# Expert routing by pairs of batches inside the expert units, and a reordered attention head

## The chip, the cores and the metric

One core of one Trainium2 chip runs the whole kernel. The time is the device time of one launch in microseconds (us), less is better. The times are the median of three runs.

## The reference

```python
# x: 4 batches (B) x 1024 tokens (T) x 256 (C); 8 experts (E), hidden size 1024 (H), 16 heads
def ffn(x, gate_w, w1, w2):
    cap = 2 * T // E                                        # 256 tokens for each expert and batch
    probs = softmax(x @ gate_w, axis=-1)
    top_p, top_idx = top_k(transpose(probs, (0, 2, 1)), cap)  # each expert picks its tokens
    xin = take(x, top_idx)
    h = gelu(einsum('BElC,ECH->BElH', xin, w1))
    y = einsum('BElH,EHC->BElC', h, w2) * top_p[..., None]
    return zeros_like(x).at[b_idx, top_idx].add(y)

x = x + 0.5 * ffn(layernorm(x), gate_w, w1, w2)
x = x + attention(layernorm(x), W1, b1, Wp, bp)            # 16 heads of 16, causal
x = x + 0.5 * ffn(layernorm(x), gate_w, w1, w2)
```

## The kernel before

Five stages follow one another, each in a block of its own that all engines leave together: norm and gate, experts, attention, and experts again (attention also makes the second gate). An experts block first finds, for all 4 batches and 8 experts at once, the threshold that leaves 256 tokens, by 15 rounds of three trial thresholds: VectorE (DVE) compares, TensorE (PE) counts, DVE decides. Then 16 units follow, one expert with one pair of batches each: GpSimd (POOL) gathers 512 rows, PE transposes them and multiplies up (8 steps), ScalarE (ACT) does the Gelu, DVE splits the result into a high and a low part, and PE multiplies down, one unit later; DVE scales and POOL adds the rows to the output by indirect DMA. Every product is three fp32r products of high and low parts. The list of tokens of a unit comes from one-hot compares on DVE and matmuls with one column on PE. Attention's head normalises one batch, splits weights, makes the first queries and keys and takes all row maxima of the first group of heads before its first scores.

Of the kernel before, what the change touches and what calls it, by code (L numbers as in the profile page):

```python
# [15 lines left out]
P = 128  # L16
# [89 lines left out]
class Gate(Moments):  # L106
# [5 lines left out]
    def __init__(self, s, sb, sem, turn, score, tag, like=None):  # L112
        super().__init__(s, sb, sem, tag)
        self.turn, self.score = turn, score
        self.row = sb(f"row{tag}", [P, s.TT, s.ROW], F32)
# [117 lines left out]
def gate_softmax_back(g, dve, chain, nth, prob, b):  # L233

    s = g.s
    dve.wait_ge(g.ex_ready, nth + 1)
    chain.did(dve.tensor_reduce(g.tot[:], g.ex[:], AX.X, ALU.add))
    chain.settle()
    chain.did(dve.reciprocal(g.inv[:], g.tot[:]))
    chain.settle()  # L240
    chain.did(dve.tensor_tensor(g.row[:, :, s.C:s.ROW], g.ex[:],
                                g.inv[:].unsqueeze(2).to_broadcast([P, s.TT, s.E]), ALU.mult))
    chain.settle()
    dve.tensor_copy(prob[:, ds(b * s.TT * s.E, s.TT * s.E)].rearrange("p (t e) -> p t e", t=s.TT),
                    g.row[:, :, s.C:s.ROW]).then_inc(g.prob_ready, 1)
# [16 lines left out]
def norm_block(nc, s, c, x, table, acc, prob):  # L262

    with ExitStack() as ctx:
# [4 lines left out]
        for b in range(s.B):  # L269
            gates.append(Gate(s, sb, c.sem, ps(f"turn_n{b}", [P, 1, BANK]), ps(f"score_n{b}", [P, 2 * P]), f"_n{b}",  # L270
                              like=gates[0] if gates else None))
# [7 lines left out]
        def _(sp):  # L279
# [43 lines left out]
        def _(dve):  # L323
# [14 lines left out]
            for b, g in batches:  # L338
                gate_softmax_back(g, dve, chains[b], 0, prob, b)

# [5 lines left out]
class Constants:  # L346
    def __init__(self, nc, ctx, s, gate_w):
# [8 lines left out]
        self.slot = sb("slot", [P, s.CAP], F16)  # L356
# [16 lines left out]
    def patterns(self, s, sb):  # L373

        self.slot_i = sb("slot_i", [P, s.CAP], I32)
# [17 lines left out]
def make_more_constants(nc, c, s, pool):  # L393
# [13 lines left out]
    pool.iota(c.slot_i[:], pattern=[[1, s.CAP]], base=1, channel_multiplier=0).then_inc(c.made, 1)  # L407
# [17 lines left out]
class Route:  # L425

    def __init__(self, nc, s, c, sb, sem, count, run, lists, prob, index):
        self.nc, self.s, self.c, self.prob, self.index = nc, s, c, prob, index
        B, E, TT, BE = s.B, s.E, s.TT, s.BE
        self.thr = sb("thr", [P, BE], I32)
        self.base = sb("base", [P, 3, BE], I32)
        self.trial = sb("trial", [P, 3, BE], I32)
        self.kept = sb("kept", [P, 3, BE], F32)  # L440
        self.add = sb("add", [P, BE], I32)
        self.tries = sb("tries", [P, 3, B, TT, E], BF16)
        self.over = sb("over", [P, B, TT, E], BF16)
        self.equal = sb("equal", [P, B, TT, E], BF16)
        self.need = sb("need", [P, BE], F32)
        self.fits = sb("fits", [P, B, TT, E], BF16)
        self.taken = sb("taken", [P, B, TT, E], BF16)
        self.rank = sb("rank", [P, E, B, TT], F32)
        self.hot = sb("hot", [P, 2, TT, s.CAP], F16)

        self.count, self.run, self.lists = count, run, lists
# [4 lines left out]
def route_search(r, dve):  # L456

    s, c = r.s, r.c
    B, TT, E = s.B, s.TT, s.E
    pv = r.prob[:].rearrange("p (b t e) -> p b t e", b=B, t=TT)  # L460

    def spread(v):

        return v.rearrange("p (b e) -> p b e", b=B).unsqueeze(2).to_broadcast([P, B, TT, E])

    def compare():

        for m in range(3):
            dve.tensor_tensor(r.tries[:, m], pv, spread(r.trial[:, m, :].bitcast(F32)), ALU.is_ge).then_inc(r.tried, 1)  # L469

    def prepare(n):

        steps = c.digit_i[:].rearrange("p d m -> p (d m)")[:, ds(3 * n, 3)]
        chain.did(dve.tensor_tensor(r.base[:], r.thr[:].unsqueeze(1).to_broadcast([P, 3, s.BE]),  # L474
                                    steps.unsqueeze(2).to_broadcast([P, 3, s.BE]), ALU.bitwise_or))

    def propose():
        chain.did(dve.tensor_tensor(r.trial[:], r.base[:], r.add[:].unsqueeze(1).to_broadcast([P, 3, s.BE]), ALU.bitwise_or))  # L478
        chain.settle()

    chain = Chain(dve, r.dve)
# [3 lines left out]
    prepare(0)  # L485
    chain.settle()
    propose()
    compare()
    prepare(1)
    ahead, STEPS = chain.n, 5  # L490
    with dve.Fori(0, DIGITS // TOGETHER) as i:
        for n in (TOGETHER * i + k for k in range(TOGETHER)):
            chain = Chain(dve, r.dve, ahead + STEPS * n)

            dve.wait_ge(r.counted, n + 1)
            chain.did(dve.tensor_scalar(r.kept[:], r.count, float(s.CAP), c.digit_f[:, ds(n, 1)], ALU.is_ge, ALU.mult))  # L496
            chain.settle()
            with r.nc.allow_low_precision(reason="sums of at most three equal powers of two, exact"):
                chain.did(dve.tensor_reduce(r.add[:], r.kept[:].rearrange("p m k -> p k m"), AX.X, ALU.add))  # L499
            chain.settle()  # L500

            propose()
            compare()

            chain.did(dve.tensor_tensor(r.thr[:], r.thr[:], r.add[:], ALU.bitwise_or))
            chain.settle()
            prepare(n + 2)
            assert chain.n == STEPS
    chain = Chain(dve, r.dve, ahead + STEPS * DIGITS)
    chain.settle()  # L510
    dve.wait_ge(r.tried, 3 * (DIGITS + 1))
    dve.tensor_tensor(r.over[:], pv, spread(r.thr[:].bitcast(F32)), ALU.is_gt)
    dve.tensor_tensor(r.equal[:], pv, spread(r.thr[:].bitcast(F32)), ALU.is_equal).then_inc(r.tried, 1)
    dve.wait_ge(r.counted, DIGITS + 1)
    chain.did(dve.tensor_scalar(r.need[:], r.count[:, 0, :], -1.0, float(s.CAP), ALU.mult, ALU.add))
    chain.settle()
    chain.did(dve.tensor_tensor(r.fits[:], r.run.rearrange("p t (b e) -> p b t e", b=B), spread(r.need[:]), ALU.is_le))
# [4 lines left out]
    dve.wait_ge(r.counted, DIGITS + 2)  # L522
    chain.did(dve.tensor_tensor(r.rank[:].rearrange("p e b t -> p b t e"),
                                r.run.rearrange("p t (b e) -> p b t e", b=B), r.fits[:], ALU.mult))
# [3 lines left out]
def route_count(r, pe):  # L528

    s, c = r.s, r.c  # L530

    def totals(out, mask):

        for t in range(s.TT):
            last = pe.matmul(out, c.ones[:], mask(t), start=(t == 0), stop=(t == s.TT - 1))
        return last

    def running(mask):

        for t in range(s.TT):  # L540
            for before in range(t):
                pe.matmul(r.run[:, t, :], c.ones[:], mask[:, :, before, :], start=(before == 0), stop=False)
            last = pe.matmul(r.run[:, t, :], c.upto[:], mask[:, :, t, :], start=(t == 0), stop=True)
        return last

    with pe.Fori(0, DIGITS // TOGETHER) as i:
        for n in (TOGETHER * i + k for k in range(TOGETHER)):
            for m in range(3):
                pe.wait_ge(r.tried, 3 * n + m + 1)
                last = totals(r.count[:, m, :], lambda t: r.tries[:, m, :, t, :])  # L550
            last.then_inc(r.counted, 1)
    pe.wait_ge(r.tried, 3 * (DIGITS + 1) + 1)
    totals(r.count[:, 0, :], lambda t: r.over[:, :, t, :])
    running(r.equal).then_inc(r.counted, 1)
    pe.wait_ge(r.tried, 3 * (DIGITS + 1) + 2)
    running(r.fits).then_inc(r.counted, 1)


def route_hot(r, dve, u, first, last):

    s = r.s
    for n in range(first, last):
        ins = dve.tensor_scalar(r.hot[:, n // s.TT, n % s.TT, :], r.c.slot[:],  # L563
                                r.rank[:].rearrange("p e b t -> p (e b t)")[:, ds(2 * s.TT * u + n, 1)], None, ALU.is_equal)
    if last == 2 * s.TT:
        ins.then_inc(r.hot_ready, 1)


def route_list(r, pe, u, first=False):

    s = r.s
    if not first:
        pe.wait_ge(r.index_ready, u)
    pe.wait_ge(r.hot_ready, u + 1)
    for b in range(2):
        for h in range(s.SH):
            for t in range(s.TT):
                last = pe.matmul(r.lists[:, b * s.SH + h:b * s.SH + h + 1], r.hot[:, b, t, h * P:(h + 1) * P],  # L578
                                 r.c.tok[:, t:t + 1], start=(t == 0), stop=(t == s.TT - 1))
# [3 lines left out]
def route_index(r, dve, u, half):  # L583
# [3 lines left out]
    first = r.c.first[:].rearrange("p b h -> p (b h)")[:, half * s.Q:(half + 1) * s.Q]  # L587
    dve.tensor_tensor(r.index[:, ds(u * s.Q, s.Q)], r.lists, first, ALU.add).then_inc(r.index_ready, 1)

def experts_block(nc, s, c, w1, w2, table, acc, prob, index, tag):

# [1027 lines left out]
```

## Time and profile before

| what | before |
|---|---|
| time, median of three (lowest to highest) | 1831.97 us (1829.35 to 1834.77) |
| the profiled execution: its time, its span | 1833.78 us, 1832.0 us |
| PE, DVE, ACT, POOL busy | 83%, 68%, 35%, 28% of the span |
| first experts block, 132 to 520 us: PE busy, DVE busy | 385.79 and 263.59 of 388 us |
| attention's head, 520 to 620 us: PE busy, mean granted clock | 39.20 of 100 us, 0.60 |
| attention behind it, 620 to 1340 us: PE, DVE busy | 638.82 and 524.94 of 720 us |
| second experts block, 1465 to 1832 us: PE busy | 357.35 of 367 us |
| one indirect scatter-add (L736) on POOL, mean of 64 | 1604 ns |
| one compare of all probabilities with one trial (L469), mean | 421 ns |
| eight normalising operations of the gate (L163, 1345.39 us) | 2.67 us |

The rows of the page give busy time by engine; a line of the timeline gives start, duration, engine, source line, the operation and, in brackets, the idle time of that engine just before it and what ended it. The granted clock is the share of full TensorE clock.

### The profile page before, as it was taken

What the parts mean: (1) busy time and instruction counts of PE and PEld (TensorE: products, weight loads), DVE (VectorE), ACT (ScalarE), POOL (GpSimd) and SP (SyncE); (2) the same over time, 40 slices, a digit from 0 to 9 for tenths busy, and PEclk for the clock granted to TensorE, in tenths of its full rate; (3) what the DMA queues carried; (4) which work ended last, traced back from release to release, by engine and by line L of the source; (5) the groups of instructions that cost most, each with busy time, mean ns of one, the idle gap of its engine ahead of it and who ended that gap; (6) DMA issues with size and microseconds to landing.
All of it is one profiled execution on the core that took longest, in us unless ns stands there. A gap on an engine that the chain in (4) does not pass through costs nothing. (4 is left out here: it accounts for less than half of the span.)

```text
span 1832.0 us, 31576 instructions
## 1 busy us (share of the span) xinstructions
PE 1523.9 (83%) x10976; PEld 1106.2 (60%) x10976; DVE 1250.5 (68%) x3664; ACT 636.0 (35%) x1092; POOL 507.1 (28%) x457
## 2 busy tenths in 40 slices
PE   4239999999933889898998889988843799999997
PEld 2238999999933434453445444543332699999997
DVE  6667667777533778778777877776358677676763
ACT  2113333333201155544454445434610333333321
POOL 2023445444341012111211121112100344444443
PEclk9559999999976588998799879986965899999999
DMA  5423443343232243342334233423020243443322
GB/s 184 144 73 82 87 88 74 84 93 69 33 72 60 60 101 77 78 86 86 80 72 81 92 81 68 81 65 69 2 96 22 89 94 89 87 88 75 82 47 29
DMA packets 84990, 142.87 MB, mean 78 GB/s; under 512 B 10816, under 2 KB 69056, under 8 KB 81728
## 3 DMA queue, kind: packets, MB, share of 16 engines
q1 hardware_dynamic: 60096, 106.72, 22.0%
q0 software_dynamic: 24768, 34.62, 11.3%
q8 instruction: 61, 1.00, 0.2%
q14 instruction: 65, 0.53, 0.1%
HBM read 94.64 MB, written 50.59 MB: 79 GB/s over the span
## 5 line engine op out<-in xcount | busy, mean ns | idle before, releaser
L1466 ACT ACTIVATE expo_a<-bankB_a 128x1024 f32<-128x1024 f32 (+3 forms) x384 | 299.2, 811 | 305.9 <-PE bankB_a L1400 303.4
L842 ACT ACTIVATE act_f<-up 128x512 f32<-128x512 f32 x256 | 153.4, 599 | 474.7 <-PE up L777 464.4
L1383 PE MATMUL bankA_a<-sk_a,sq_a 63*128 63x512 f32 (+3 forms) x768 | 252.3, 464 | 62.3 <-DVE first_top_a L1531 20.3
L795 PE MATMUL down<-w_hi,h_hi 128*128 128x256 f32 x1024 | 289.0, 282 | 2.8 <-DVE h_lo L906 2.8
L795 PE MATMUL down<-w_hi,h_lo 128*128 128x256 f32 x1024 | 289.8, 283 | 0.0
L795 PE MATMUL down<-w_lo,h_hi 128*128 128x256 f32 x1024 | 289.6, 283 | 0.0
L1383 PEld LDWEIGHTS bankA_a<-sk_a,sq_a 63*128 63x128 f32 x768 | 120.4, 209 | 248.2 <-DVE first_top_a L1531 103.7
L899 DVE CAST h_hi<-act_f 128x512 fp32r<-128x512 f32 x256 | 112.0, 438 | 221.4 <-ACT act_f L842 211.7
L1308 POOL TENSOR_SCALAR_AFFINE_SELECT expo_a<-expo_a 128x512 f32<-128x512 f32 x128 | 81.4, 638 | 547.0 <-ACT expo_a L1466 547.0
L777 PE MATMUL up<-xs_hi,w_hi 128*128 128x512 f32 x512 | 209.0, 408 | 4.6 <-DVE xs_lo L867 4.6
L795 PEld LDWEIGHTS down<-w_hi,h_hi 128*128 128x128 f32 x1024 | 195.4, 191 | 14.3 <-DVE h_lo L906 4.1
L1400 PE MATMUL bankB_a<-sq_a,sk_a 64*128 64x512 f32 (+3 forms) x768 | 198.1, 427 | 6.4 <-DMA sq_a<-ntopT_a 3.7
L777 PE MATMUL up<-xs_lo,w_hi 128*128 128x512 f32 x512 | 203.0, 396 | 0.0
L795 PEld LDWEIGHTS down<-w_lo,h_hi 128*128 128x128 f32 x1024 | 195.4, 191 | 9.3
L777 PE MATMUL up<-xs_hi,w_lo 128*128 128x512 f32 x512 | 200.8, 392 | 0.0
L795 PEld LDWEIGHTS down<-w_hi,h_lo 128*128 128x128 f32 x1024 | 195.4, 191 | 0.0
L1416 PE MATMUL bankO_a<-expo_a,val_a 128*32 128x512 f32 (+3 forms) x1536 | 181.5, 548 | 1.7 <-POOL expo_a L1308 1.5
L1531 DVE TENSOR_REDUCE first_top_a<-bankA_a 128x1 f32<-128x512 f32 x256 | 167.2, 685 | 21.3 <-PE bankA_a L1383 19.2
L906 DVE TENSOR_TENSOR h_lo<-act_f,h_hi 128x512 fp32r<-128x512 f32 x256 | 175.7, 686 | 1.1
L727 POOL DMA_INDIRECT rows<-table,slots x128 | 151.4, 1183 | 58.6 <-POOL slots L721 29.4
L1535 DVE CUSTOM_DVE_ANT_0 bankA_a<-bankA_a,later,first_top_a 128x128 f32<-128x128 f32 (+3 forms) x256 | 132.7, 555 | 37.6 <-PE bankA_a L1383 36.5
L736 POOL DMA_INDIRECT x<-y,slots x64 | 102.7, 1604 | 181.5 <-DVE y L891 161.9
(172 smaller groups left out, 2325.1 us busy)
## 6 DMA issues: line engine op xcount, KB each, us to landing
w_in<-in_L_ffn_w_dram SPq DMA_DIRECT2D x32, 1024.0 KB, 6.4
sq_a<-q_rows SPq DMA_DIRECT2D x32, 256.0 KB, 5.3
sk_a<-k_rows SPq DMA_DIRECT2D x32, 256.0 KB, 6.9
table<-row_n SPq DMA_DIRECT2D x4, 1056.0 KB, 8.2
table<-row_a SPq DMA_DIRECT2D x4, 1056.0 KB, 4.9
xin<-in_L_attn_x_dram SPq DMA_DIRECT2D x4, 1024.0 KB, 9.6
xin_a<-x SPq DMA_DIRECT2D x4, 1024.0 KB, 6.6
q_rows<-qk_hi_a SPq DMA_DIRECT2D x16, 256.0 KB
```

Of the source, the lines that this page charges most:

```text
L727: pool.indirect_dma_start(rows[:, k % 2, q, :], None, table, bass.IndirectOffsetOnAxis(lists[:, k % 4, q:q + 1], 0)).then_inc(gathered[k % ...
L777: last = pe.matmul(up[:, j % 2, :], w[:, eb, kc, j * P:(j + 1) * P], x[:, b, kc, :], start=(n == 0), stop=(n == len(terms) - 1))
L795: last = pe.matmul(down[:, q % 2, 0:C], h[:, b, j, q * P:(q + 1) * P], w[:, eb, j, :], start=(n == 0), stop=(n == len(terms) - 1))
L842: up_ring.emptied(act.activation(act_f[:, j % 2, :], up[:, j % 2, :], ACT.Gelu))
L899: dve.tensor_copy(h_hi[:, k % 2, j, :], act_f[:, j % 2, :]).then_inc(h_hi_ready, 1)
L906: act_ring.emptied(dve.tensor_tensor(h_lo[:, k % 2, j, :], act_f[:, j % 2, :], h_hi[:, k % 2, j, :].bitcast(F32), ALU.subtract))
L1383: pe.matmul(bankA[:, k, 0:k1 - k0], sq[rows, g % NS, h % 2, qt * P:(qt + 1) * P], sk[rows, g % NS, h % 2, k0:k1], start=True, stop=True).t ...
L1400: last = pe.matmul(bankB[:, p, x, 0:HALF - cols(i)], sk[rows, g % NS, p, kt * P:(kt + 1) * P], sq[rows, g % NS, p, q0:(half + 1) * HALF], ...
L1416: last = pe.matmul(bankO[32 * h:32 * (h + 1), 0, cols(i):HALF], val[:, kt, v0:v0 + 32], ex[:, i % NX, h, 0:HALF - cols(i)], start=(kt == 0 ...
L1466: ringB.emptied(act.activation(ex[:, i % NX, p:G:2, 0:HALF - cols(i)], bankB[:, p, :, 0:HALF - cols(i)], ACT.Exp, scale=SCALE))
L1531: ringA.emptied(dve.tensor_reduce(before, bankA[:, k, 0:n], AX.X, ALU.max))
L1535: ringA.emptied(dve.tensor_tensor_reduce(bankA[:, k, 0:n], bankA[:, k, 0:n], c.later[:, BANK - n:BANK], 1.0, before if k0 else -3e38, ALU. ...
```

## The change

An experts block searches the thresholds of one pair of batches first (a round has one compare of 384 elements and 8 counting matmuls, where there were three compares of 256 and 24 matmuls), lists and gathers three units of that pair, and starts them; the rounds of the other pair stand inside the steps of the first two units, one round a step. The splitting of expert 0's weights stands inside the first search's rounds. One expert's weights are loaded twice, so there are 9 loads. Lists use 128 slots and two columns of tokens (16 matmuls for 32). Down products are taken in the same unit, one hidden tile for all four output tiles at a time, so that all four outputs of a unit end together. ACT does each Gelu twice (full and rounded), in place of DVE's cast. Nobody waits for the gate's table at the end of norm and attention; the first gather of a pair does. The copy of x to the accumulator is issued behind the first weights. In attention's head, POOL clears the query and key buffers once normalisation is done and not once its factors are known, the transfers of group 5 come behind the first-half maxima of group 4, and group 4's second-half maxima move into the first steps of group 4's own scores.

The diff is cut to its core; of functions that were rewritten only the new lines are shown.

```diff
-            sp.dma_start(acc, x.rearrange("b t c -> (b t) c")).then_inc(c.acc_init, 16)
             for b, g in batches:
                 gate_table(g, sp, 0, table, b)
-            for b, g in batches:
-                sp.wait_ge(g.table_out, 32)
...
+def route_try(r, dve, chain, p):
+    TT, R = r.s.TT, r.R
+    chain.did(dve.tensor_tensor(r.trial[:], r.base[:], r.wide(r.add[:]), ALU.bitwise_or))
+    chain.settle()
+    dve.tensor_tensor(r.tries[:], r.of_pair(p).unsqueeze(1).to_broadcast([P, 3, TT, R]),
+                      r.trial[:].bitcast(F32).unsqueeze(2).to_broadcast([P, 3, TT, R]), ALU.is_ge).then_inc(r.tried, 1)
+def route_base(r, dve, chain, n):
+    chain.did(dve.tensor_tensor(r.base[:], r.wide(r.thr[:]),
+                                r.c.digit_i[:, n, :].unsqueeze(2).to_broadcast([P, 3, r.R]), ALU.bitwise_or))
+def route_open(r, dve, chain, p):
     dve.memset(r.add[:], 0)
     chain.did(dve.memset(r.thr[:], 0))
     chain.settle()
+    route_base(r, dve, chain, 0)
...
+def route_kept(r, dve, chain, p, n):
+    dve.wait_ge(r.counted, r.STAGES * p + n + 1)
+    chain.did(dve.tensor_scalar(r.kept[:], r.count, float(r.s.CAP), r.c.digit_f[:, n:n + 1], ALU.is_ge, ALU.mult))
+def route_add(r, dve, chain):
     chain.settle()
+    with r.nc.allow_low_precision(reason="sums of at most three equal powers of two, exact"):
+        chain.did(dve.tensor_reduce(r.add[:], r.kept[:].rearrange("p m k -> p k m"), AX.X, ALU.add))
+def route_next(r, dve, chain, p, n):
     chain.settle()
+    if n + 1 < DIGITS:
+        route_try(r, dve, chain, p)
+    chain.did(dve.tensor_tensor(r.thr[:], r.thr[:], r.add[:], ALU.bitwise_or))
+    chain.settle()
...
+def route_fill(r, dve, chain, p):
+    dve.wait_ge(r.counted, r.STAGES * p + DIGITS + 1)
+    chain.did(dve.tensor_scalar(r.need[:], r.count[:, 0, :], -1.0, float(r.s.CAP), ALU.mult, ALU.add))
+    chain.settle()
+    chain.did(dve.tensor_tensor(r.fits[:], r.run, r.spread(r.need[:]), ALU.is_le))
     chain.settle()
     chain.did(dve.tensor_tensor(r.taken[:], r.fits[:], r.equal[:], ALU.mult))
     chain.settle()
     dve.tensor_tensor(r.fits[:], r.taken[:], r.over[:], ALU.add).then_inc(r.tried, 1)
+def route_place(r, dve, chain, p):
+    TT, R = r.s.TT, r.R
+    dve.wait_ge(r.counted, r.STAGES * p + DIGITS + 2)
+    chain.did(dve.tensor_tensor(r.rank[:], r.run, r.fits[:], ALU.mult))
     chain.settle()
...
+def route_count(r, pe, p, n):
+    pe.wait_ge(r.tried, r.STAGES * p + n + 1)
+    for t in range(r.s.TT):
+        last = pe.matmul(r.count, r.c.ones[:], r.tries[:, :, t, :], start=(t == 0), stop=(t == r.s.TT - 1))
+    last.then_inc(r.counted, 1)
...
+def route_hot(r, dve, unit, first, last):
+    e, p = unit
+    TT = r.s.TT
     for n in range(first, last):
+        b, t = n // TT, n % TT
+        k = b * r.s.E + e
+        ins = dve.tensor_scalar(r.hot[:, b, t, :], r.c.slot[:], r.place[:, p, t, k:k + 1], None, ALU.is_equal)
+    if last == 2 * TT:
         ins.then_inc(r.hot_ready, 1)
 
+def route_list(r, pe, u, unit):
+    e, p = unit
+    TT = r.s.TT
+    if u:
         pe.wait_ge(r.index_ready, u)
     pe.wait_ge(r.hot_ready, u + 1)
     for b in range(2):
+        k = b * r.s.E + e
+        for t in range(TT):
+            last = pe.matmul(r.lists[:, 2 * b:2 * b + 2], r.hot[:, b, t, :], r.token[:, p, :, t, k],
+                             start=(t == 0), stop=(t == TT - 1))
     last.then_inc(r.listed, 1)
...
+    LOADS = list(range(E)) + [0]
+    SLOT = [0, 1, 0, 0, 1, 0, 1, 0, 1]
+    USES = [(0, 0), (1, 0), (2, 0), (2, 1), (1, 1)] + [(n, p) for n in range(3, E) for p in range(2)] + [(E, 1)]
+    U = len(USES)
+    UNITS = [(LOADS[n], p) for n, p in USES]
+    LAST_USE = [max(u for u in range(U) if USES[u][0] == n) for n in range(len(LOADS))]
+    PIECES = {}
+    for n in range(1, len(LOADS)):
+        before = max([LAST_USE[m] for m in range(n) if SLOT[m] == SLOT[n]], default=-1)
+        first = [u for u in range(U) if USES[u][0] == n][0]
+        if first - before >= 3:
+            steps = [(before + 1, j, w, j) for w, j in [(1, j) for j in range(J)]] + [(before + 2, j, 2, j) for j in range(J)]
+        else:
+            steps = [(first - 1, k // 2, 1 + k // J, k % J) for k in range(2 * J)]
+        for u, j, w, k in steps:
+            PIECES.setdefault((u, j), []).append((n, w, k))
+    EARLY_LIST = 3
+    HOTS, LISTS = {}, {}
+    for v in range(EARLY_LIST, U):
+        if v == EARLY_LIST:
+            u, spans, at = 2, [(0, 8), (8, 16)], 2
+        elif v == EARLY_LIST + 1:
+            u, spans, at = 2, [None] * 3 + [(0, 6), (6, 11), (11, 16)], 7
+        else:
+            u, spans, at = v - 2, [(0, 3), (3, 6), (6, 9), (9, 12), (12, 14), (14, 16)], 7
+        for j, span in enumerate(spans):
+            if span:
+                HOTS[u, j] = (v,) + span
+        LISTS[u, at] = v
+    TURN_AT = {u: 5 for u in range(U - 1)}
+    TURN_AT[EARLY_LIST - 1] = 6
+    DOWNS = [[(1, 6)], [(1, 7)], [], [(0, 0)], [(0, 1)], [(0, 2)], [(0, 3), (0, 4)], [(0, 5)]]
+    ROUNDS = {(n // J, n % J): n for n in range(DIGITS)}
...
+            def gather(u):
+                if u in (0, EARLY_LIST):
+                    for written, value in table_out[UNITS[u][1]]:
+                        pool.wait_ge(written, value)
+                if u >= 4:
+                    pool.wait_ge(added[u % 2], dma_total(u - 4))
                 pool.wait_ge(r.index_ready, u + 1)
+                pool.tensor_copy(lists[:, u % 4, :], index[:, u * Q:(u + 1) * Q]).then_inc(list_ready, 1)
+                if u >= 2:
                     pool.wait_ge(turned, KC * (u - 1))
                     pool.wait_ge(gained, u - 1)
+                hold(list_ready, u + 1)
                 for q in range(Q):
+                    pool.indirect_dma_start(rows[:, u % 2, q, :], None, table,
+                                            bass.IndirectOffsetOnAxis(lists[:, u % 4, q:q + 1], 0)
...
+            def multiply_down(u, j):
+                n = USES[u][0]
+                slot, k = SLOT[n], (J * u + j) % HR
+                pe.wait_ge(w2_ready, J * n + j + 1)
+                pe.wait_ge(h_ready, J * u + j + 1)
+                for q in range(Q):
+                    if j == 0 and u:
+                        pe.wait_ge(drained, Q * (u - 1) + q + 1)
+                    cut = slice(q * P, (q + 1) * P)
+                    terms = ((h_hi, w2_hi), (h_hi, w2_lo), (h_lo, w2_hi))
+                    for m, (h, w) in enumerate(terms):
+                        last = pe.matmul(down[:, q, 0:C], h[:, k, cut], w[:, slot, j, :],
+                                         start=(j == 0 and m == 0), stop=(j == J - 1 and m == len(terms) - 1))
+                    if j == J - 1:
+                        last.then_inc(down_done, 1)
+                if j < J - 1:
+                    last.then_inc(h_used, 1)
+            for n in range(DIGITS):
+                route_count(r, pe, 0, n)
+            route_ties(r, pe, 0)
+            route_rank(r, pe, 0)
+            for v in range(EARLY_LIST):
...
+                    multiply_up(u, j)
+                    if (u, j) in ROUNDS:
+                        route_count(r, pe, 1, ROUNDS[u, j])
+                    if (u, j) == LAST_ROUND:
+                        route_ties(r, pe, 1)
+                    if (u, j) in LISTS:
+                        route_list(r, pe, LISTS[u, j], UNITS[LISTS[u, j]])
+                    if u + 1 < U:
+                        if j == TURN_AT[u]:
+                            turn_rows(u + 1, 0)
+                        if j == TURN_AT[u] + 1:
+                            turn_rows(u + 1, 1)
+                    for before, k in DOWNS[j]:
+                        if u >= before:
+                            multiply_down(u - before, k)
+                    if (u, j) == LAST_ROUND:
+                        route_rank(r, pe, 1)
+            multiply_down(U - 1, J - 2)
+            multiply_down(U - 1, J - 1)
...
+                    weight_hi(0, w, j)
+            rows_hi(0, 0)
+            rows_hi(0, 1)
+            for u in range(U):
+                for j in range(J):
+                    k = J * u + j
+                    act.wait_ge(up_done, k + 1)
+                    if k >= 2:
+                        act.wait_ge(h_ready, k - 1)
+                    act.activation(act_f[:, j % 2, :], up[:, j % 2, :], ACT.Gelu)
+                    wait_hidden_free(k)
+                    up_ring.emptied(act.activation(h_hi[:, k % HR, :], up[:, j % 2, :], ACT.Gelu))
+                    for n, w, m in PIECES.get((u, j), []):
...
+            def hidden_lo(u, j):
+                k = J * u + j
+                up_ring.wait_emptied(dve, k)
+                dve.tensor_tensor(h_lo[:, k % HR, :], act_f[:, j % 2, :], h_hi[:, k % HR, :].bitcast(F32),
+                                  ALU.subtract).then_inc(h_ready, 1)
+            def scale(u):
+                dve.wait_ge(gained, u + 1)
+                if u >= 2:
+                    dve.wait_ge(added[u % 2], dma_total(u - 2))
+                for q in range(Q):
+                    dve.wait_ge(down_done, Q * u + q + 1)
+                    dve.tensor_scalar(y[:, u % 2, q, :], down[:, q, 0:C], gain[:, u % 2, q:q + 1], None,
+                                      ALU.mult).then_inc(drained, 1)
+            route_open(r, dve, chain, 0)
+            for n in range(DIGITS):
+                route_kept(r, dve, chain, 0, n)
+                if FIRST_W1 <= n < FIRST_W1 + J // 2:
+                    weight_lo(0, 1, 2 * (n - FIRST_W1))
+                if FIRST_W2 <= n < FIRST_W2 + J // 2:
+                    weight_lo(0, 2, 2 * (n - FIRST_W2))
+                route_add(r, dve, chain)
+                if FIRST_W1 <= n < FIRST_W1 + J // 2:
+                    weight_lo(0, 1, 2 * (n - FIRST_W1) + 1)
+                if FIRST_W2 <= n < FIRST_W2 + J // 2:
+                    weight_lo(0, 2, 2 * (n - FIRST_W2) + 1)
+                route_next(r, dve, chain, 0, n)
+            route_split(r, dve, 0)
+            route_fill(r, dve, chain, 0)
+            route_place(r, dve, chain, 0)
+            for v in range(EARLY_LIST):
+                route_hot(r, dve, UNITS[v], 0, 2 * s.TT)
+                route_index(r, dve, v, UNITS[v])
+            rows_lo(0, 0)
+            rows_lo(0, 1)
+            gains(0)
+            route_open(r, dve, chain, 1)
+            for u in range(U):
                 for j in range(J):
                 for j in range(J):
+                    pieces = PIECES.get((u, j), [])
+                    n = ROUNDS.get((u, j))
+                    if (u, j) == LAST_ROUND:
+                        route_split(r, dve, 1)
+                    if n is not None:
+                        route_kept(r, dve, chain, 1, n)
+                    for piece_of in pieces[:1]:
+                        weight_lo(*piece_of)
+                    if n is not None:
+                        route_add(r, dve, chain)
+                    hidden_lo(u, j)
+                    if j == 1 and u:
+                        scale(u - 1)
+                    if n is not None:
+                        route_next(r, dve, chain, 1, n)
+                    if (u, j) == LAST_ROUND:
+                        route_fill(r, dve, chain, 1)
+                    if (u, j) == (EARLY_LIST - 1, 0):
+                        route_place(r, dve, chain, 1)
+                    for piece_of in pieces[1:]:
+                        weight_lo(*piece_of)
+                    if (u, j) in HOTS:
+                        v, first, last = HOTS[u, j]
+                        route_hot(r, dve, UNITS[v], first, last)
+                    if (u, j) in LISTS:
+                        route_index(r, dve, LISTS[u, j], UNITS[LISTS[u, j]])
+                    if u + 1 < U:
+                        if j == TURN_AT[u]:
+                            rows_lo(u + 1, 0)
+                        if j == TURN_AT[u] + 1:
+                            rows_lo(u + 1, 1)
+                            gains(u + 1)
+            scale(U - 1)
...
-    SHARES = spread_over(EARLY, SIZES[:3]) + spread_over(LATE, SIZES[3:])
-    assert len(SHARES) == N - 1
+    def of_group(ahead, shares):
+        return [[(ahead,) + m for m in share] for share in shares]
+    SHARES = of_group(1, spread_over(EARLY, SIZES[:3]) + spread_over(LATE, SIZES[3:]))
+    FIRST_SHARES = (of_group(0, spread_over(LATE, SIZES[:3]))
+                    + of_group(1, spread_over(EARLY, SIZES[3:6]) + spread_over(LATE, SIZES[6:])))
+    TOPS = {3: (1, 0), N - 1: (1, 1)}
+    FIRST_TOPS = {2: (0, 1), 6: (1, 0), N - 1: (1, 1)}
+    assert len(SHARES) == len(FIRST_SHARES) == N - 1
     TURNS = [(ch, half) for ch in range(KC) for half in range(2)]
     PAIRS = TT // 2
...
             (4, 8): [("rows",)], (4, 9): ROW, (4, 11): [("gate",)]}
     HEAD = Segment([("load",), ("weights",), ("stats",), ("split",), ("norm",)] + X + [("ready",), ("qk", 4, 0), ("qk", 4, 1), ("spill", 4)]
-                   + [("stack", 4)] + VALUES + [("qk", 5, 0), ("qk", 5, 1), ("spill", 5), ("stack", 5)]
-                   + [("max", 4) + m for m in EARLY] + [("top", 4, 0)] + [("max", 4) + m for m in LATE] + [("top", 4, 1)]
+                   + [("stack", 4)] + VALUES + [("qk", 5, 0), ("qk", 5, 1), ("spill", 5)]
+                   + [("max", 4) + m for m in EARLY] + [("top", 4, 0), ("stack", 5)]
                    + list(once(group(4, first=True), {})))
...
-                        pool.wait_ge(m1.rstd_ready, 1)
+                        pool.wait_ge(an_ready, 1)
                         pool.memset(sk[:].bitcast(F32), 1.0).then_inc(filled, 1)
...
+        with ExitStack() as front:
+            rows = [front.enter_context(nc.sbuf_tensor(f"row_n{b}", [P, s.TT, s.ROW], F32)) for b in range(s.B)]
+            written = norm_block(nc, s, c, x, table, prob, rows)
+            experts_block(nc, s, c, w1, w2, table, x1, prob, index, "_1", written, copied=x)
+        with ExitStack() as back:
+            gate = Gate(s, lambda n, sh, d: back.enter_context(nc.sbuf_tensor(n, sh, d)), c.sem, None, None, "_a")
+            attention_block(nc, s, c, x1, W1, b1, Wp, bp, x2, table, prob, gate)
+            written = [[(gate.table_out, 16 * (s.B // 2 + 1))], [(gate.table_out, 16 * (s.B + 1))]]
+            experts_block(nc, s, c, w1, w2, table, x2, prob, index, "_2", written)
```

## Rows read from the trace of the kernel before

**Rows 1.** Timeline of VectorE, the first instruction of each experts block.

```profile
60.38 0.09 DVE L482 MEMSET add<- 128x32 int32 x1 [12.19 <-PEq L264]
...
1361.62 0.09 DVE L482 MEMSET add<- 128x32 int32 x1 [5.19 <-PEq L1121]
```

**Rows 2.** Timeline of the first search: two rounds' starts, and the first expert product.

```profile
62.84 0.32 DVE L496 TENSOR_SCALAR kept<-turn,digit_f 128x96 f32<-128x96 f32 x1 [0.44 <-PE turn L535]
...
65.47 0.32 DVE L496 TENSOR_SCALAR kept<-turn,digit_f 128x96 f32<-128x96 f32 x1
...
129.88 0.80 PE L777 MATMUL up<-xs_hi,w_hi 128*128 128x512 f32 x1 [1.41 <-DVE xs_lo L867]
```

**Rows 3.** Timeline of attention's head: normalisation, first-half and second-half maxima done.

```profile
545.15 12.99 DVE L1502 TENSOR_SCALAR xin_a<-xin_a,mean_var_x,rstd_x 128x256 f32<-128x256 f32 x8
...
604.69 0.28 DVE L1543 TENSOR_SCALAR ntopT_a<-bankA_a 16x128 fp32r<-16x128 f32 x1 [0.47 <-PE bankA_a L1389]
...
624.34 0.28 DVE L1543 TENSOR_SCALAR ntopT_a<-bankA_a 16x128 fp32r<-16x128 f32 x1 [0.47 <-PE bankA_a L1389]
```

More of the change, by code:

```diff
@@ L259, in gate_start, with norm_block @@
     g.turn_ring.start(eng)
-def norm_block(nc, s, c, x, table, acc, prob):
+def norm_block(nc, s, c, x, table, prob, rows):
     with ExitStack() as ctx:
@@ L339, in _ @@
                 gate_softmax_back(g, dve, chains[b], 0, prob, b)
+    return [[(g.table_out, 32) for g in pair] for pair in pairs]
 class Constants:
@@ L425, with __init__ @@
 class Route:
-    def __init__(self, nc, s, c, sb, sem, count, run, lists, prob, index):
+    HALF = 2
+    def __init__(self, nc, s, c, sb, sem, spare, prob, index):
         self.nc, self.s, self.c, self.prob, self.index = nc, s, c, prob, index
[L436 to L451, printed above, removed]
+        TT, R = s.TT, 2 * s.E
+        self.R = R
+        self.thr = sb("thr", [P, R], I32)
+        self.base = sb("base", [P, 3, R], I32)
+        self.trial = sb("trial", [P, 3, R], I32)
+        self.kept = sb("kept", [P, 3, R], F32)
+        self.add = sb("add", [P, R], I32)
+        self.tries = sb("tries", [P, 3, TT, R], BF16)
+        self.over = sb("over", [P, TT, R], BF16)
+        self.equal = sb("equal", [P, TT, R], BF16)
+        self.need = sb("need", [P, R], F32)
+        self.fits = sb("fits", [P, TT, R], BF16)
+        self.taken = sb("taken", [P, TT, R], BF16)
+        self.rank = sb("rank", [P, TT, R], F32)
+        self.far = sb("far", [P, TT, R], F16)
+        self.place = sb("place", [P, 2, TT, R], F32)
+        self.token = sb("token", [P, 2, 2, TT, R], F16)
+        self.hot = sb("hot", [P, 2, TT, P], F16)
+        self.count = spare[:, 0:3 * R].rearrange("p (m k) -> p m k", m=3)
+        self.run = spare[:, 3 * R:(3 + TT) * R].rearrange("p (t k) -> p t k", t=TT)
+        self.lists = spare[:, (3 + TT) * R:(3 + TT) * R + 4]
@@ L452, in __init__ @@
         self.dve, self.tried, self.counted = sem("route_dve"), sem("tried"), sem("counted")
         self.hot_ready, self.listed, self.index_ready = sem("hot_ready"), sem("listed"), sem("index_ready")
[L456 to L481, printed above, removed]
+    STAGES = DIGITS + 2
@@ L484, in route_search @@
     chain.settle()
-    prepare(0)
+    route_base(r, dve, chain, 0)
     chain.settle()
[L487 to L508, printed above, removed]
@@ L559, in route_hot @@
-def route_hot(r, dve, u, first, last):
-    s = r.s
+    chain.did(dve.tensor_scalar(r.far[:], r.rank[:], float(P), None, ALU.is_gt))
+    chain.settle()
+    chain.did(dve.scalar_tensor_tensor(r.place[:, p], r.far[:], -float(P), r.rank[:], ALU.mult, ALU.add))
+    tok = r.c.tok[:].unsqueeze(2).to_broadcast([P, TT, R])
+    chain.did(dve.tensor_tensor(r.token[:, p, 1], r.far[:], tok, ALU.mult))
+    chain.settle()
+    chain.did(dve.tensor_tensor(r.token[:, p, 0], tok, r.token[:, p, 1], ALU.subtract))
@@ new lines, in route_place, with route_running @@
+    chain.settle()
+def route_count(r, pe, p, n):
[3 more added lines that the diff above has]
+    last.then_inc(r.counted, 1)
+def route_running(r, pe, mask):
+    for t in range(r.s.TT):
+        for before in range(t):
+            pe.matmul(r.run[:, t, :], r.c.ones[:], mask[:, before, :], start=(before == 0), stop=False)
+        last = pe.matmul(r.run[:, t, :], r.c.upto[:], mask[:, t, :], start=(t == 0), stop=True)
+    return last
@@ L562, in route_hot, with route_ties, route_rank @@
+def route_ties(r, pe, p):
+    pe.wait_ge(r.tried, r.STAGES * p + DIGITS + 1)
+    for t in range(r.s.TT):
+        pe.matmul(r.count[:, 0, :], r.c.ones[:], r.over[:, t, :], start=(t == 0), stop=(t == r.s.TT - 1))
+    route_running(r, pe, r.equal).then_inc(r.counted, 1)
+def route_rank(r, pe, p):
+    pe.wait_ge(r.tried, r.STAGES * p + DIGITS + 2)
+    route_running(r, pe, r.fits).then_inc(r.counted, 1)
+def route_hot(r, dve, unit, first, last):
+    e, p = unit
+    TT = r.s.TT
     for n in range(first, last):
-        ins = dve.tensor_scalar(r.hot[:, n // s.TT, n % s.TT, :], r.c.slot[:],
-                                r.rank[:].rearrange("p e b t -> p (e b t)")[:, ds(2 * s.TT * u + n, 1)], None, ALU.is_equal)
@@ L580, in route_list, with route_index @@
     last.then_inc(r.listed, 1)
-def route_index(r, dve, u, half):
+def route_index(r, dve, u, unit):
     s = r.s
     dve.wait_ge(r.listed, u + 1)
-    first = r.c.first[:].rearrange("p b h -> p (b h)")[:, half * s.Q:(half + 1) * s.Q]
-    dve.tensor_tensor(r.index[:, ds(u * s.Q, s.Q)], r.lists, first, ALU.add).then_inc(r.index_ready, 1)
-def experts_block(nc, s, c, w1, w2, table, acc, prob, index, tag):
-    J, KC, Q, U, C, H = s.J, s.KC, s.Q, s.U, s.C, s.H
+    first = r.c.first[:].rearrange("p b h -> p (b h)")[:, unit[1] * s.Q:(unit[1] + 1) * s.Q]
+    dve.tensor_tensor(r.index[:, u * s.Q:(u + 1) * s.Q], r.lists, first, ALU.add).then_inc(r.index_ready, 1)
@@ L693, in experts_block, with wait_slot_free @@
+        def wait_slot_free(eng, n, w):
+            last = max([LAST_USE[m] for m in range(n) if SLOT[m] == SLOT[n]], default=None)
+            if last is not None and w == 1:
+                eng.wait_ge(up_done, J * (last + 1))
+            elif last is not None:
+                eng.wait_ge(down_done, Q * (last + 1))
         block = ctx.enter_context(nc.Block())
@@ L756, in _ @@
+            gather(0)
+            for u in range(U):
+                if u + 1 < U:
+                    gather(u + 1)
+                if u == 1 and copied is not None:
+                    pool.wait_ge(c.acc_init, 16)
+                if u:
+                    add(u - 1)
+            add(U - 1)
+            for u in (U - 2, U - 1):
+                pool.wait_ge(added[u % 2], dma_total(u))
         @block.tensor
         def _(pe):
-            def turn_rows(u, k):
-                pe.wait_ge(gathered[k % 2], dma_total(u, k))
-                for kc in range(KC):
-                    turn_ring.wait_free(pe, KC * u + kc)
-                    for q in range(Q):
-                        last = pe.transpose(turn[:, kc, q * P:(q + 1) * P],
-                                            rows[:, k % 2, q, kc * P:(kc + 1) * P], c.ident[:])
-                    last.then_inc(turned, 1)
@@ L767, in multiply_up, with turn_rows @@
-            def multiply_up(u, k, j):
-                b, eb = k % 2, k // 2
+            def turn_rows(u, kc):
+                if kc == 0:
+                    pe.wait_ge(gathered[u % 2], dma_total(u))
+                turn_ring.wait_free(pe, KC * u + kc)
+                for q in range(Q):
+                    last = pe.transpose(turn[:, q * P:(q + 1) * P], rows[:, u % 2, q, kc * P:(kc + 1) * P], c.ident[:])
+                last.then_inc(turned, 1)
+            def multiply_up(u, j):
+                n = USES[u][0]
+                slot = SLOT[n]
@@ L775, in multiply_up @@
                          for w, x in ((w1_hi, xT_hi), (w1_hi, xT_lo), (w1_lo, xT_hi))]
-                for n, (w, x, kc) in enumerate(terms):
-                    last = pe.matmul(up[:, j % 2, :], w[:, eb, kc, j * P:(j + 1) * P], x[:, b, kc, :],
-                                     start=(n == 0), stop=(n == len(terms) - 1))
+                for k, (w, x, kc) in enumerate(terms):
+                    last = pe.matmul(up[:, j % 2, :], w[:, slot, kc, j * P:(j + 1) * P], x[:, u % 2, kc, :],
+                                     start=(k == 0), stop=(k == len(terms) - 1))
@@ L812, in _ @@
-            route_list(r, pe, 1)
-            turn_rows(0, 0)
-            steps(pe, body)
-            for step in range(2 * Q):
-                multiply_down(U - 1, (U - 1) % LOOP, step)
+            def multiply_down(u, j):
+                n = USES[u][0]
+                slot, k = SLOT[n], (J * u + j) % HR
[13 more added lines that the diff above has]
+                    last.then_inc(h_used, 1)
@@ L854, in _, with weight_hi @@
-            for j in range(J):
-                w1_piece(0, 0, j)
-            for j in range(J):
-                w2_piece(0, 0, j)
-            rows_hi(0, 0, reused=False)
-            steps(act, body)
+                act.wait_ge(turned, KC * u + kc + 1)
+                act.activation(xT_hi[:, u % 2, kc, :], turn[:], ACT.Copy).then_inc(xs_hi_ready, 1)
+            def weight_hi(n, w, j):
+                loaded, ready = ((w1_loaded, w1_hi_ready), (w2_loaded, w2_hi_ready))[w - 1]
+                if j == 0:
+                    act.wait_ge(loaded, 16 * (n + 1))
+                    wait_slot_free(act, n, w)
+                whole, hi, _ = piece(w, SLOT[n], j)
+                act.activation(hi, whole, ACT.Copy).then_inc(ready, 1)
@@ L918, in _ @@
[L918 to L930 removed]
+            chain = Chain(dve, r.dve)
@@ new lines, in rows_lo, with gains @@
+            def rows_lo(u, kc):
+                if u >= 2:
+                    dve.wait_ge(up_done, J * (u - 1))
+                dve.wait_ge(xs_hi_ready, KC * u + kc + 1)
+                turn_ring.emptied(dve.tensor_tensor(xT_lo[:, u % 2, kc, :], turn[:],
+                                                    xT_hi[:, u % 2, kc, :].bitcast(F32), ALU.subtract))
+            def gains(u):
+                dve.wait_ge(gathered[u % 2], dma_total(u))
+                dve.tensor_scalar(gain[:, u % 2, :], rows[:, u % 2, :, C + UNITS[u][0]:C + UNITS[u][0] + 1].rearrange("p q a -> p (q a)"),
+                                  0.5, None, ALU.mult).then_inc(gained, 1)
@@ L1050, in group @@
     def group(g, first=False, ahead=True, nxt=True, tail=False):
+        shares, tops_at = (FIRST_SHARES, FIRST_TOPS) if first else (SHARES, TOPS)
         for i in range(N):
-            share = SHARES[i] if ahead and i < len(SHARES) else []
+            share = [("max", g + m[0]) + m[1:] for m in shares[i]] if ahead and i < len(shares) else []
             cut = len(share) // 2
             yield "scores", g, i, 0
-            for m in share[:cut]:
-                yield ("max", g + 1) + m
+            yield from share[:cut]
             yield "scores", g, i, 1
@@ L1076, in group @@
                 yield "stack", g + 2
-            if ahead and i == 3:
-                yield "top", g + 1, 0
-            if ahead and i == N - 1:
-                yield "top", g + 1, 1
+            if ahead and i in tops_at:
+                yield "top", g + tops_at[i][0], tops_at[i][1]
             yield "beside", g, i
```

356 lines of the change are left out of this document (100 added, 256 removed).

## The prediction

> Inside the units and in attention PE is the bound: 385.79 of 388 us busy in the first experts block. The change can win only in the stretches where PE idles: ahead of each block's first product and in attention's head.
>
> Before the searches DVE idled 12.19 and 5.19 us [rows 1], mostly for the table's writes; leaving that wait to the gather gives 10 + 3 us. A round lasts 2.63 us, and the first product came 69.5 us after the search began [rows 2]. With one compare of 384 elements for three of 256 (about 0.55 us for 1.09) and smaller steps around it a round should last about 1.9: 11 us over 15 rounds. Weight pieces inside the rounds cost 6 and free 3 behind them; narrower lists and compares give 3. So each block's start gains 11, twice 22 us.
>
> In the head, normalisation took 12.99 us while POOL cleared buffers, where eight such operations took 2.67 elsewhere: 10 us. The second-half maxima held the chain for 19.6 us [rows 3]; inside the first group DVE must still do them, so I count 8.
>
> Against this: the other pair's search puts about 120 counting and 90 ranking matmuls on PE and makes the first two units wait for DVE's chain, 10 us a block net of cheaper lists. All four outputs of the last unit now end together, so three scatter-adds of 1.6 us stand behind it: 5 us a block. That is 30.
>
> Sum: 13 + 22 + 18 - 30 = 23 us less; the other units stay at PE's pace.
>
> It ends slower if the new order within the units, with two Gelus on ACT and a round in each step, stalls PE 1.5 us in every one of 32 units beside the above: 48 us more, so 1856 us.
>
> I predict 1809 us, 1788 to 1824, with chances 0.91 faster, 0.03 the same, 0.06 slower.

## The result, and the profile after

Four executions of each kernel; the table ahead of the prediction has three of those of before.

| | before | after |
|---|---|---|
| time, median (lowest to highest) | 1830.66 us (1820.51 to 1834.77) | 1854.12 us (1846.09 to 1856.37) |
| ratio | | 1.0124, 95% interval 1.0091 to 1.0157 |
| span of the profiled execution | 1832.0 us | 1854.3 us |

The change made the kernel 1.2% slower. The forecast was 23 us faster, in a range of 1788 to 1824 us.

The rows of after that answer to [rows 1] and [rows 2], from the timeline of the experts blocks' starts:

```profile
50.70 0.07 DVE L487 MEMSET add<- 128x16 int32 x1 [3.26 <-PEq L264]
...
1377.37 0.07 DVE L487 MEMSET add<- 128x16 int32 x1 [0.94 <-PEq L1218]
```

```profile
52.49 0.27 DVE L499 TENSOR_SCALAR kept<-spare,digit_f 128x48 f32<-128x48 f32 x1 [0.48 <-PE spare L562]
...
54.43 0.27 DVE L499 TENSOR_SCALAR kept<-spare,digit_f 128x48 f32<-128x48 f32 x1 [0.27 <-PE spare L562]
...
106.91 0.79 PE L820 MATMUL up<-xs_hi,w_hi 128*128 128x512 f32 x1 [1.41 <-DVE xs_lo L932]
```

The idle times in front of the searches fell by 8.9 and 4.3 us, a round lasts 1.94 us for 2.63, and the first product comes at 106.91 us for 129.88. All that came as forecast or better. Attention's head, which answers to [rows 3]:

```profile
543.18 2.68 DVE L1597 TENSOR_SCALAR xin_a<-xin_a,mean_var_x,rstd_x 128x256 f32<-128x256 f32 x8
...
590.07 0.28 DVE L1638 TENSOR_SCALAR ntopT_a<-bankA_a 16x128 fp32r<-16x128 f32 x1 [0.47 <-PE bankA_a L1484]
...
621.33 0.28 DVE L1638 TENSOR_SCALAR ntopT_a<-bankA_a 16x128 fp32r<-16x128 f32 x1 [0.48 <-PE bankA_a L1484]
...
657.84 0.27 DVE L1638 TENSOR_SCALAR ntopT_a<-bankA_a 16x128 fp32r<-16x128 f32 x1
```

The first-half maxima are done 14.6 us earlier than before (590.07 for 604.69). The last row is the next group's first half: the kernel before has it at 641.48 us, so after is 16.4 us late there, 31 us lost within one group. At the end of attention (the last copy into prob) the lag is 20.0 us, 1376.22 for 1356.23. Attention works through groups of four heads, counted from 4 for the first batch. For each group SyncE first writes the queries and keys out to DRAM (the spill, L1342) and then reads them back in the layout that the products need (L1352). The row maxima of a group reach its score products by a transfer too (L1361), in two halves. What TensorE waited for in that group is in the answer on waits, after, 585 to 680 us (total us, times, longest):

```profile
PE bankB_a L1495 <- DMA sq_a<-ntopT_a: 22.1, 2, 18.1
PE bankA_a L1484 <- DVE tops_a L1630: 2.7, 2, 1.5
```

In the kernel before the same question for 600 to 664 us gives 1.2 us:

```profile
PE bankB_a L1400 <- DMA sq_a<-ntopT_a: 1.2, 1, 1.2
```

The timelines of TensorE and of the DMA queue of SyncE, after, tell how the 18.1 us came about:

```profile
614.33 0.57 SPq L1342 DMA_DIRECT2D q_rows<-qk_hi_a  x1
...
617.79 1.22 SPq L1342 DMA_DIRECT2D k_rows<-qk_lo_a  x1
629.58 0.77 SPq L1352 DMA_DIRECT2D sq_a<-q_rows  x2
...
632.25 0.88 SPq L1352 DMA_DIRECT2D sk_a<-k_rows  x2
633.18 2.51 SPq L1361 DMA_DIRECT2D sq_a<-ntopT_a  x4
```

```profile
642.37 0.80 PE L1495 MATMUL bankB_a<-sq_a,sk_a 64*128 64x512 f32 x2 [18.09 <-DMA sq_a<-ntopT_a]
```

The maxima were ready at 621.6 us, and TensorE ran out of other work 2.7 us later. SyncE issues in program order, and ahead of their transfer (L1361) stand the eight transfers of group 6's queries and keys (L1352), which wait until group 6's spill (L1342) has landed: 8.0 us of waiting, 3.6 us of issuing, and 9.2 us from the issue of the maxima's own transfer to the start of the scores.

### The profile page after: what moved, and what is told of

The parts are those of the page before. It is cut to its first block and busy times, and to the rows that moved or that the text cites. A ratio compares the mean times of both kernels' runs of the same rounds, so it can differ in the third digit from the quotient of the medians.

```text
span 1854.3 us, 28906 instructions
## 1 busy us (share of the span) xinstructions
PE 1528.1 (82%) x10384; PEld 1084.6 (58%) x10384; DVE 1151.2 (62%) x3582; ACT 766.7 (41%) x1380; POOL 481.6 (26%) x453
## 3 DMA queue, kind: packets, MB, share of 16 engines
q0 software_dynamic: 24576, 34.10, 11.3%
## 5 line engine op out<-in xcount | busy, mean ns | idle before, releaser
L837 PE MATMUL down<-w_hi,h_hi 128*128 128x256 f32 x1024 | 297.4, 290 | 0.0
L948 DVE TENSOR_TENSOR w_lo<-w_in,w_hi 128x256 fp32r<-128x256 f32 x288 | 121.4, 422 | 257.2 <-ACT w_hi L890 256.9
L1478 PEld LDWEIGHTS bankA_a<-sk_a,sq_a 63*128 63x128 f32 x768 | 120.6, 212 | 254.6 <-DVE first_top_a L1626 100.9
L1495 PE MATMUL bankB_a<-sq_a,sk_a 64*128 64x512 f32 (+3 forms) x768 | 203.0, 434 | 28.2 <-DMA sq_a<-ntopT_a 25.6
L1511 PE MATMUL bankO_a<-expo_a,val_a 128*32 128x512 f32 (+3 forms) x1536 | 186.0, 560 | 0.6 <-POOL expo_a L1403 0.3
L1626 DVE TENSOR_REDUCE first_top_a<-bankA_a 128x1 f32<-128x512 f32 x256 | 167.1, 685 | 27.7 <-PE bankA_a L1478 25.8
L914 ACT ACTIVATE h_hi<-up 128x512 fp32r<-128x512 f32 x256 | 151.9, 594 | 0.0
L771 POOL DMA_INDIRECT rows<-table,slots x128 | 133.5, 1043 | 61.6 <-issue 33.4
```

Of the source, the lines that this page charges most:

```text
L771: pool.indirect_dma_start(rows[:, u % 2, q, :], None, table, bass.IndirectOffsetOnAxis(lists[:, u % 4, q:q + 1], 0)).then_inc(gathered[u % ...
L837: last = pe.matmul(down[:, q, 0:C], h[:, k, cut], w[:, slot, j, :], start=(j == 0 and m == 0), stop=(j == J - 1 and m == len(terms) - 1))
L914: up_ring.emptied(act.activation(h_hi[:, k % HR, :], up[:, j % 2, :], ACT.Gelu))
L948: dve.tensor_tensor(lo, whole, hi.bitcast(F32), ALU.subtract).then_inc(ready, 1)
L1478: pe.matmul(bankA[:, k, 0:k1 - k0], sq[rows, g % NS, h % 2, qt * P:(qt + 1) * P], sk[rows, g % NS, h % 2, k0:k1], start=True, stop=True).t ...
L1495: last = pe.matmul(bankB[:, p, x, 0:HALF - cols(i)], sk[rows, g % NS, p, kt * P:(kt + 1) * P], sq[rows, g % NS, p, q0:(half + 1) * HALF], ...
```

## The experiments

### The transfers of group 6 behind the maxima's

```diff
             if nxt and i == 1:
                 yield "spill", g + 2
-                yield "stack", g + 2
+                if not first:
+                    yield "stack", g + 2
             if ahead and i in tops_at:
                 yield "top", g + tops_at[i][0], tops_at[i][1]
+            if nxt and first and i == 2:
+                yield "stack", g + 2
```

> The changed kernel (1854.1 us), with one step moved in the order of transfers: in the first group of attention the row-transfers of group 6's queries and keys are issued behind those of group 4's second-half maxima, not ahead of them. Theory A (transfer order): TensorE's wait of 18.1 us for the second-half maxima's transfer comes from SyncE, which waits for group 6's spill and issues eight large transfers ahead of it. The wait then falls below 3 us, and the time to 1838 us if the stretch behind it stays at half clock, to 1826 us if that stretch gets its clock back. Rival B (the maxima themselves): second-half maxima inside the group keep VectorE and TensorE waiting for each other whatever the transfers do; the wait only changes its releaser, and the time stays within 5 us of 1854.

Measured: 1835.0 us (ten executions, 1825.7 to 1843.1, all below the lowest of after), ratio to before 1.0018 (0.9993 to 1.0044). The waits, 595 to 665 us, and TensorE's two waits in the timeline:

```profile
PE bankB_a L1498 <- DMA sq_a<-ntopT_a: 10.0, 2, 5.9
```

```profile
598.35 0.80 PE L1498 MATMUL bankB_a<-sq_a,sk_a 64*128 64x512 f32 x2 [4.02 <-DMA sq_a<-ntopT_a]
...
634.51 0.79 PE L1498 MATMUL bankB_a<-sq_a,sk_a 64*128 64x512 f32 x2 [5.93 <-DMA sq_a<-ntopT_a]
```

Theory A holds: one step in the order of transfers carried 19 us, give or take some 8 by the two intervals. The wait fell from 18.1 to 5.9 us, not below 3: from the issue of the transfer at 625.9 us (timeline of SyncE) to the scores at 634.5 pass 8.6 us, and TensorE had other work for only 2.7 of them. That is 12.2 us.

The rest is a matter of TensorE's clock, but not of the clock right behind the wait. The windows from the end of the wait to the next three rows of first-half or second-half maxima, of after and then of this run (after the window and its length come the busy times with their counts, PE first; then the granted clock, the DMA share and GB/s):

```profile
642.37:657.84 15.47, 15.25 (x61) 7.22 (x62) 10.13 (x35) 6.52 (x7) 0.00 (x0) 0.50 0.00 0
657.84:679.07 21.23, 20.02 (x88) 7.41 (x85) 14.94 (x40) 7.57 (x10) 2.54 (x4) 0.66 0.01 1
679.07:696.75 17.68, 16.56 (x87) 8.49 (x87) 11.21 (x40) 7.04 (x12) 2.54 (x4) 0.82 0.23 75
```

```profile
634.51:649.98 15.47, 15.25 (x61) 7.22 (x62) 10.13 (x34) 6.52 (x7) 0.00 (x0) 0.50 0.62 102
649.98:667.80 17.82, 15.36 (x88) 5.84 (x85) 14.95 (x40) 7.58 (x10) 2.54 (x4) 0.93 0.01 1
667.80:683.03 15.23, 13.87 (x87) 6.95 (x87) 11.22 (x42) 6.99 (x12) 2.54 (x4) 1.00 0.29 87
```

Behind either wait the first stretch took the same 15.47 us at 1.2 GHz (0.50). The two stretches after it took 5.9 us longer in after, at 0.66 and 0.82 where this run had 0.93 and 1.00. That the long wait is the reason is not shown: the kernel before has 0.57 from 680 to 700 us without such a wait. These are also single executions: ahead of this group the run with the transfers swapped was already 4.3 us later than after (first-half maxima at 594.37 for 590.07). The 12.2 us of waiting are firm, the 6 us of the clock are not.

### The second-half maxima ahead of the first scores

```diff
-        shares, tops_at = (FIRST_SHARES, FIRST_TOPS) if first else (SHARES, TOPS)
+        shares, tops_at = SHARES, TOPS
...
                    + [("max", 4) + m for m in EARLY] + [("top", 4, 0), ("stack", 5)]
+                   + [("max", 4) + m for m in LATE] + [("top", 4, 1)]
```

> The changed kernel, with group 4's second-half maxima back ahead of its first scores; the later clearing and the later transfers of group 5 stay. Both theories expect the first group's loss to go, and 1820 to 1824 us (1854.1 less the 34.6 us by which the end of attention lies later than before, plus nothing). If it is as slow as 1838 us or more, the later transfers of group 5 are at fault and not the maxima. Against the run with the transfers swapped, it says what moving the maxima is worth once their transfer goes out at once: by theory A that run is level or faster by up to 8 us (my prediction's gain), by rival B slower by 25 us or more.

Measured: 1823.6 us, ratio 0.9968 (0.9947 to 0.9988), the only variant here that is faster than before. In its waits for 595 to 665 us the maxima's transfer does not appear:

```profile
PE bankA_a L1479 <- DVE tops_a L1631: 1.9, 5, 0.6
PE bankA_a L1485 <- DVE tops_a L1631: 1.8, 2, 1.2
```

So the later transfers of group 5 are not at fault, and taking the maxima into the group costs 30.5 us in all (1854.1 less 1823.6). Both sizes given for the difference to the run above were wrong: that run is 11 us slower, neither up to 8 faster nor 25 slower. Its two exposed waits, 4.0 and 5.9 us, are 10 of the 11. In the better of the two orders tried, too, the maxima inside the group are a loss; ahead of the scores, each half's transfer lands while TensorE has other work.

### The head as it was, the experts new

```diff
-                        pool.wait_ge(an_ready, 1)
+                        pool.wait_ge(m1.rstd_ready, 1)
...
-                   + [("stack", 4)] + VALUES + [("qk", 5, 0), ("qk", 5, 1), ("spill", 5)]
-                   + [("max", 4) + m for m in EARLY] + [("top", 4, 0), ("stack", 5)]
+                   + [("stack", 4)] + VALUES + [("qk", 5, 0), ("qk", 5, 1), ("spill", 5), ("stack", 5)]
+                   + [("max", 4) + m for m in EARLY] + [("top", 4, 0)] + [("max", 4) + m for m in LATE] + [("top", 4, 1)]
```

The shares are those of the run above.

> The new experts blocks with attention's head as it was before the change (clearing, transfers and maxima). Theory A puts the whole measured loss in the head, so it expects the time of the kernel before, 1832 us within 4. Rival C (the experts blocks are slower as a whole, by their first five units and their ends) expects 1845 us or more.

Measured: 1833.3 us against 1832.8 for the kernel before in the same comparison, ratio 0.9999 (0.9979 to 1.002). The new experts blocks, as a whole, are worth nothing, and the measured loss lies in the head. Against the run with the maxima ahead, the old clearing and the old place of group 5's transfers together cost 9.7 us. In its timeline the first of the eight normalising operations took 10.74 us:

```profile
544.11 10.74 DVE L1597 TENSOR_SCALAR xin_a<-xin_a,mean_var_x,rstd_x 128x256 f32<-128x256 f32 x1
```

### The second pair's rounds ahead of the first unit

```diff
+            for n in range(DIGITS):
+                route_count(r, pe, 1, n)
+            route_ties(r, pe, 1)
+            route_rank(r, pe, 1)
             for u in range(U):
                 for j in range(J):
                     multiply_up(u, j)
-                    if (u, j) in ROUNDS:
-                        route_count(r, pe, 1, ROUNDS[u, j])
...
             route_open(r, dve, chain, 1)
+            for n in range(DIGITS):
+                route_kept(r, dve, chain, 1, n)
+                route_add(r, dve, chain)
+                route_next(r, dve, chain, 1, n)
+            route_split(r, dve, 1)
+            route_fill(r, dve, chain, 1)
             for u in range(U):
```

The calls inside the units are gone.

> The changed kernel, with the second pair's 15 rounds and ranking ahead of the first unit's products in place of inside the first two units. Each block's start grows by 15 rounds of 1.94 us and about 4.5 us of ranking, 34 us. Theory D (the rounds stall and load the first units): the stretch from the first to the sixth gain, 136.1 us now and 109.6 before, shrinks by 12 us or more, and the kernel takes 1854 + 68 - 24 = 1898 us. Rival E (the stretch is long for its lists, its doubled weight pieces and its late gathers): it shrinks by 4 us at most, and the kernel takes 1914 us or more.

Measured: 1888.2 us (only two executions, 1881.9 and 1894.4), ratio 1.031 (1.0246 to 1.0375), 34 us above the changed kernel. The first product came at 141.7 us, and the stretch from the first to the sixth gain (VectorE takes a unit's scale factors when the unit's rows are there, so gains mark the pace of the units) took 154.3 us, of which 33.7 are the rounds that now stand in it: 120.6 for 136.1. Theory D holds, with 15.5 us in place of 12. The units themselves are no slower than before: 109.6 us there, and 11.3 us of down products that the new order does earlier (from the last gain to the start of the last scaling took 39.0 us before and 27.7 after), make 120.9. In the changed kernel TensorE's waits from 104 to 220 us were

```profile
PE spare L562 <- DVE tries L475: 5.6, 8, 1.8
PE spare L612 <- DVE hot L597: 2.6, 1, 2.6
PE turn L806 <- DVE xs_lo L932: 2.3, 3, 1.4
PE up L820 <- DVE xs_lo L932: 1.7, 2, 1.4
PE spare L571 <- DVE fits L538: 0.8, 1, 0.8
```

The rows by line for the same stretch give 5.8 us for the 120 counting matmuls and 4.4 us for the 80 ranking ones. With the waits of 5.6 and 0.8 us for the rounds' compares that is 16.6 us. The waits for gathered rows that VectorE splits (xs_lo) are 4.0 us here and 0.7 us in this run. All of it together is more than 15.5 us, so parts overlap and no exact division follows, but the search's own matmuls and its waits are the bulk.

## Why the prediction was wrong

The main cause of the measured outcome is the place of one transfer in attention's first group of heads. The change put the row maxima of the group's second half into that group's own steps. They reach the score products by a transfer, and TensorE ran out of other work 2.7 us after they were ready. In SyncE's program order that transfer stands behind eight transfers of a later group's queries and keys, and these wait until the same queries and keys have been written out (the spill). The maxima were ready at 621.6 us, their transfer went out at 633.2, and TensorE stood still for 18.1 us until 642.4. Issuing it ahead of the eight, and changing nothing else, took the kernel from 1854.1 to 1835.0 us. Taking the maxima ahead of the first scores again gave 1823.6 us, so the move cost 30.5 us in all where 8 us of gain were forecast.

Point by point, what was forecast and what was found:

| term | forecast | found |
|---|---|---|
| table's wait off the start of both searches | -13 | -13.2 (12.19 to 3.26, 5.19 to 0.94 us) |
| search to first product, both blocks | -22 | -28 (69.5 to 56.2 and 69.6 to 55.3 us) |
| clearing behind normalisation | -10 | -10 (12.99 to 2.68 us; -9.7 between two kernels that also differ in the place of group 5's transfers) |
| second-half maxima inside the group | -8 | +30.5 (1854.1 us, and 1823.6 with them ahead; +29 by the ratios to before) |
| the other pair's rounds inside two units | +20 | +31 (from the scale factors of the first unit to those of the sixth 136.1 us in the first block, 120.6 without the rounds, taken twice) |
| outputs that end together | +10 | +10.6 (9.4 to 14.7 us from the start of the last scaling to the next stage's load in the first block, 9.2 to 14.4 us to the end of the kernel in the second) |

The found column adds up to 21 us slower; the measured medians differ by 23.5.

The step that failed is the fourth: "inside the first group DVE must still do them, so I count 8". It treated the maxima as work for VectorE and TensorE alone. It left out that each half's maxima reach the scores by a transfer, and whose turn it is in the queue that issues it. With the maxima inside and their transfer issued ahead of the eight, the kernel was still 11 us slower than with the maxima ahead of the first scores, 10 of them waits of 4.0 and 5.9 us for the maxima's transfers. The other 19 us are the place in the queue: 12.2 us of them are wait. Another 6 us lie in two later stretches that ran at a granted clock of 0.66 and 0.82, for 0.93 and 1.00 with the transfer issued first; that the wait brought these about is not shown, since right behind it both kernels ran at 0.50 for the same 15.5 us.

The Trainium skill, page "DMA: Bandwidth & Descriptors", section "Anatomy of one DMA — SWDGE (gpsimd) path", says that "DMA engines do not wait on semaphores": a wait is taken by the issuing sequencer before dispatch. The trace agrees for SyncE's queue: what was ready at 621.6 us was issued at 633.2, because SyncE itself was waiting for the spill until 629.6 and then issued the eight transfers.

The prediction named one way to be slower, a stall in each of 32 units. That was wrong. Its 1856 us (1857 by its own terms, 1809 and 48) lies near the result by luck: steady units keep 24.36 us each for 24.33, and the new experts blocks with attention's head as before gave 1833.3 us against 1832.8. Their gain of 41 us at the starts is just given back, 31 by the rounds inside the units and 10.6 at the ends. Of these terms the search's gain came out 6 us better than forecast (28 for 22), and the cost of the rounds 11 us worse: 15.5 us a block for 10.

The clearing term held in size. VectorE normalised in the same on-chip memory in which GpSimd was clearing other buffers. The Trainium skill, page "GPSIMD Engine Reference", section "1. Specifications", says that the two share their interfaces to it, with contention for some forms of VectorE instruction. The trace fits that, though it does not tell which of those forms this is: the eight operations took 12.99 us beside the clearing, and 2.68 with the clearing behind them.

## What to carry to other kernels

When work that ends in a transfer is moved closer to its user, follow the transfer too: which steps stand ahead of it on the issuing engine, and what they wait for. The kernel before already shows it. There the next group's first-half maxima were ready at 641.8 us, and their transfer went out at 654.7, 13 us later, behind the same spill and the same eight transfers (L1246, L1256 and L1265 there are L1342, L1352 and L1361 of after):

```profile
641.48 0.27 DVE L1543 TENSOR_SCALAR ntopT_a<-bankA_a 16x128 fp32r<-16x128 f32 x1
```

```profile
640.45 1.23 SPq L1246 DMA_DIRECT2D k_rows<-qk_lo_a  x1
651.10 0.79 SPq L1256 DMA_DIRECT2D sq_a<-q_rows  x2
...
653.79 0.88 SPq L1256 DMA_DIRECT2D sk_a<-k_rows  x2
654.71 11.53 SPq L1265 DMA_DIRECT2D sq_a<-ntopT_a  x8
```

It cost only 1.2 us there, because TensorE had other work until 662.3 us.

And a search hidden inside a stage that already keeps TensorE busy gives back part of what it saves: here 34 us were hidden in each block, and 15.5 of them came back.

## What the runs showed of the hardware that I had not expected

- Beside two clearings of 6.9 us on GpSimd, VectorE's operations were not slowed evenly: the first of the eight took 10.74 us by itself, and the other seven together 2.3 us. It ended at 554.85 us, and the clearings, by their rows, at 554.70: it ran until they ended (the new experts blocks with attention's head as before the change). In the kernel before it took 10.74 us as well, from 545.15 to 555.89 us, and the clearings end at 555.75.
- Four indirect scatter-adds in a row on GpSimd follow each other at 1.86 us, 1.55 busy and 0.30 idle in the timeline of after:

```profile
1841.10 1.55 POOL L782 DMA_INDIRECT out_dram<-y,slots  x1 [11.27 <-DVE y L964]
1842.96 1.55 POOL L782 DMA_INDIRECT out_dram<-y,slots  x1 [0.30 <-issue]
```

- One-hot compares with 128 slots in place of 256 saved only a sixth: 16 in a row took 2.69 us (at 90.19 us in after), where 16 with 256 slots took 3.23 (at 108.27 us in before).
